# Moving one of two rounding passes of an attention angle from VectorE to ScalarE

### Which function is being tuned?

```python
def _phi(x, rf, m):                 # m = 32 features, head width 8, 16 heads
    norms_sq = jnp.sum(x * x, axis=-1, keepdims=True)
    proj = jnp.einsum('bhtd,md->bhtm', x, rf)
    scale = jnp.exp(-norms_sq * 0.5) / math.sqrt(m)
    return jnp.concatenate([jnp.cos(proj), jnp.sin(proj)], axis=-1) * scale
Qf, Kf = _phi(Q, rf, m), _phi(K, rf, m)
KV = jnp.einsum('bhnd,bhnv->bhdv', Kf, V)
QKV = jnp.einsum('bhnd,bhdv->bhnv', Qf, KV)
Z = jnp.maximum(jnp.einsum('bhnd,bhd->bhn', Qf, jnp.sum(Kf, axis=2))[..., None], 1e-06)
out = (QKV / Z).transpose(0, 2, 1, 3).reshape(B, T, D) @ wo.T
```

### Which lines change?

For unit 2 of each batch, ScalarE adds the constant 1.5 * 2^23 to the angle as it reads it from PSUM, and writes the sum to the buffer `ang`. VectorE then forms (sum - constant) - angle in one operation, where it had the rounding and the subtraction before. That is the negated remainder, so the sine of unit 2 takes the negated scale; the magnitude does not change. ScalarE's new instruction stands ahead of its unit 1. A column with the constant is filled once at the start by GpSimd.

```diff
+        round_col = sb("round_col", [P, 1])
...
+            g.memset(round_col[:, :], ROUND)
...
-                    a(dst[0], ang[r].rearrange("p (a b) -> p a b", a=2), ACT.Sin, scale=TWO_PI)
+                    a(dst[0], ang[r].rearrange("p (a b) -> p a b", a=2), ACT.Sin, scale=-TWO_PI if u == 2 else TWO_PI)
...
                 if feat:
+                    act.wait_ge(S["proj_psum"], b.k(2, 4))
+                    act.wait_ge(S["feat"], b.k(0, 4))
+                    a(ang[0].rearrange("p (a b) -> p a b", a=2), F[:, 0:2, :], ACT.Identity, bias=round_col[:, 0:1])\
+                        .then_inc(S["shifted"], 1)
                     unit(b, 1)
                     unit(b, 2)
...
-                if feat:
-                    tok = round_(b, 2)
                 if head:
                     h_tok = aggregate("h", h_tok)
                 if feat:
-                    less(2, tok)
+                    src, dst = unit_views(2)
+                    dve.wait_ge(S["shifted"], b.n())
+                    v.scalar_tensor_tensor(dst, dst, ROUND, src, ALU.subtract, ALU.subtract).then_inc(S["ang"], 1)
```

More of the change, by code:

```diff
@@ L306, in build @@
             "var_h", "rstd_h", "var_t", "rstd_t", "ax", "axt_psum", "axt", "xt_lo", "qkv_psum", "qkv_used", "nrm", "scale", "vk", "krep",
-            "proj_psum", "ang", "abs", "feat", "kvt_psum", "kvt", "kv_psum", "kvm", "num_psum", "num", "numt_psum", "att",
+            "proj_psum", "shifted", "ang", "abs", "feat", "kvt_psum", "kvt", "kv_psum", "kvm", "num_psum", "num", "numt_psum", "att",
             "attt_psum", "attt", "wo_psum", "xf", "xft_psum", "xft", "logit_psum", "logit_read", "wo_used")}
@@ L328, in run_pipeline @@
             work(Batch(0, NG + 1), head=False, feat=False, tail=False, late=True)
-        ATT_POOL, ATT_DVE = 6, 30
+        ATT_POOL, ATT_DVE = 6, 28
         A_POOL, A_DVE = 8, 62
```

### Where does the old version spend its time?

How to read it: one execution, slowest core, us unless ns; L and a number is a source line. 1 busy time by engine, 2 the same in 40 slices (tenths; PEclk the granted TensorE clock), 3 DMA queues, 4 the chain that set the end, 5 groups by cost and what they waited for, 6 DMA issues and landing times.

```text
span 819.4 us, 10932 instructions
## 1 busy us (share of the span) xinstructions
PE 508.3 (62%) x3482; PEld 397.7 (49%) x3485; DVE 472.3 (58%) x1440; ACT 349.3 (43%) x559; POOL 391.0 (48%) x449
## 2 busy tenths in 40 slices
PE   1061725630579999617889888886234877777730
PEld 1031615520369999514466555453123766666630
DVE  4758888438823434228999999982593222222217
ACT  3143658451123434217788879772120222222212
POOL 3714364333365555175455455210055677777733
PEclk9996757655579999957999999997555999999985
DMA  7000000000024343310011101000001222222129
GB/s 198 0 0 1 26 0 26 26 26 1 6 58 127 104 128 104 95 48 23 21 36 40 29 23 38 14 14 13 13 1 32 68 77 77 77 77 80 53 71 262
DMA packets 55333, 43.31 MB, mean 53 GB/s; under 512 B 6904, under 2 KB 49024, under 8 KB 55296
## 3 DMA queue, kind: packets, MB, share of 16 engines
q1 hardware_dynamic: 47104, 26.06, 11.4%
q0 software_dynamic: 8192, 16.79, 7.2%
HBM read 28.15 MB, written 14.68 MB: 52 GB/s over the span
## 4 chain that ended last, share of the span: by engine, by line
PE 30%; DVE 19%; POOL 18%; issue 17%; ACT 9%; DMA 4%; SPq 2%; POOLq 0%; DVEq 0%; ACTq 0%
PE TB L1334 11%; POOL pair L537 5%; POOL y_dram L544 4%; POOL y_in L588 4%; PE TB L1388 3%; PE F L1325 2%; PE F L1327 2%; PE F L1326 2%; DMA pair<-xf_dram,gather_idx 2%; DVE kfeat L1052 2%; PE TA L1320 2%; ACT pair L654 2%; SPq L440 1%; PE F L1453 1%; PE TA L1501 1%
## 5 line engine op out<-in xcount | busy, mean ns | idle before, releaser
L707 ACT ACTIVATE hid<-F 128x1024 f32<-128x1024 f32 x64 | 65.6, 1025 | 224.9 <-PE F L1327 224.9
L537 POOL DMA_INDIRECT pair<-xf_dram,gather_idx x128 | 122.7, 959 | 63.0 <-issue 32.3
L1334 PE MATMUL TB<-ew,hid 128*128 128x128 f32 x1024 | 128.6, 288 | 0.0
L1334 PEld LDWEIGHTS TB<-ew,hid 128*128 128x128 f32 x1024 | 126.6, 205 | 0.4 <-ACT hid L707 0.4
L849 DVE CAST xt_part<-TA 128x512 fp32r<-128x512 f32 x32 | 22.1, 692 | 130.3 <-PE TA L1320 130.3
L544 POOL DMA_INDIRECT y_dram<-pair,scatter_idx x64 | 62.6, 978 | 28.7 <-issue 18.6
L588 POOL DMA_INDIRECT y_in<-y_dram,y_idx x64 | 64.6, 1009 | 22.9 <-issue 16.5
L1325 PE MATMUL F<-xt_part,ew_part 128*128 128x512 f32 x128 | 55.0, 429 | 3.0 <-DVE xt_part L850 3.0
L1320 PE MATMUL TA<-ident,pair 128*128 128x128 f32 x128 | 23.4, 313 | 50.5 <-DMA pair<-xf_dram,gather_idx 50.5
L1327 PE MATMUL F<-xt_part,ew_part 128*128 128x512 f32 x128 | 51.9, 406 | 0.0
L1326 PE MATMUL F<-xt_part,ew_part 128*128 128x512 f32 x128 | 51.6, 403 | 0.0
(11 more groups left out here) (276 smaller groups left out, 1249.1 us busy)
## 6 DMA issues: line engine op xcount, KB each, us to landing
ew<-in_L_ffn_W SPq DMA_DIRECT2D x32, 256.0 KB, 3.4
xf_dram<-xf SPq DMA_DIRECT2D x16, 256.0 KB, 2.3
y_dram<-pair SPq DMA_DIRECT2D x16, 256.0 KB, 2.5
kfeat<-y_dram SPq DMA_DIRECT2D x16, 256.0 KB, 5.1
x_all<-in_L_attn_a_x SPq DMA_DIRECT2D x8, 256.0 KB, 4.9
pair<-xf_dram,gather_idx POOLq DMA_INDIRECT x128, 2.5
out_dram<-x_all SPq DMA_DIRECT2D x8, 256.0 KB, 4.2
y_in<-y_dram,y_idx POOLq DMA_INDIRECT x64, 2.6
```

Of the source, the lines that this page charges most:

```text
L537: g.indirect_dma_start(gathered[s][:, t, :], None, xf_dram[:, :], bass.IndirectOffsetOnAxis(gather_idx[s][:, t:t + 1], 0))\
L707: a(hid[s][:, 2 * half:2 * half + 2, :], F[:, 2 * half:2 * half + 2, :], ACT.Gelu).then_inc(eh_ready, 1)
L1334: ins = mm(dst[:, t * P:(t + 1) * P], hidden(c, t), w(c), start=(t == 0 and c == 0), stop=(t == GT - 1 and c == 3))
```

### What were the times without the change?

| | |
|---|---|
| median of 3 runs | 820.81 us (819.29 to 821.03) |
| span of the profiled execution | 819.4 us |
| TensorE matmul busy | 508.3 us (62%) |
| VectorE busy | 472.3 us (58%) |
| GpSimd busy | 391.0 us (48%) |
| ScalarE busy | 349.3 us (43%) |

### What did the forecast say?

The prediction took a loop through both VectorE and ScalarE to bound attention. Steady steps +2.9, first and last full steps -0.8, step without a head +1.05 and pipeline filling +0.5 summed to +3.6 us: 824.4 us, range 821.3 to 826.8 us.

### Faster or slower?

Run time went up by 0.85%.

The changed kernel took 827.75 us (median of 4 runs, 824.25 to 833.17) against 820.92 us of the kernel before (4 runs, 819.29 to 821.29). The ratio is 1.0085 with a 95% interval of 1.0046 to 1.0125: slower by 6.8 us. The forecast of a slower kernel held; the time lies above its range of 821.3 to 826.8 us.

The account below looks back on a forecast made before the run.

Parts of the forecast that it names:

- Slower: Whole kernel: slower by over 0.2%, chance 0.80, as VectorE and ScalarE close the same loop in attention.
- The steady steps: Four steady attention steps: ScalarE's 1.05 us pass less its 0.33 us wait, 0.7 us each, 2.9 us in all.
- The first and the last full step: First and last of six full attention steps: ScalarE waited about 1.5 us, gains some 0.4 us each, -0.8 us.
- The step without a head: Attention step where ScalarE did not wait and its key cosine lies on the chain: +1.05 us.
- The filling of the pipeline: First feature step of attention, where the pipeline fills: may add 0.5 us.
- the plain sum: All forecast terms of the attention steps added up: +3.6 us, giving 824.4 us.
- The rival: VectorE's total sets attention's steady steps: seven steps return about 0.5 us each, 817.5 us; chance of over 0.2% faster 0.08.

Follow-up runs that it names:

- its column elsewhere: The changed kernel with the new 4-byte constant column allocated behind all other tensors, so no other address moves: 825.7 us, ratio 1.0047 to the kernel before.

### Why was the prediction right in its direction and too small in its size?

**The main cause.** The new ScalarE pass of 1.13 us stands ahead of the sine and cosine of the second key unit, on a loop in which ScalarE had only 0.33 us to spare in a steady step. It costs in two ways: it delays what follows on that loop, and in some batches TensorE's clock stands at half behind it. The table has the time from the first normalisation of attention to the first Gelu of the second expert layer, and the same less what the key-value products took over 3.66 us (the first product left out), in eight traces. "Filled" has throw-away matmuls in TensorE's gap ahead of the product, six in the change and three in the other two kernels:

| kernel | stage, us | slow products | over 3.66 us each, sum | less that, us |
|---|---|---|---|---|
| before | 269.97 | 0 of 7 | 0 | 269.97 |
| the change | 276.86 | 3 of 7 | 4.89 | 271.97 |
| the change, its column elsewhere | 273.74 | 1 of 7 | 1.69 | 272.05 |
| only the ScalarE pass added | 276.97 | 3 of 7 | 4.80 | 272.17 |
| only VectorE relieved | 270.11 | 3 of 7 | 4.93 | 265.18 |
| before, filled | 273.05 | 0 of 7 | 0 | 273.05 |
| the change, filled | 273.28 | 0 of 7 | 0 | 273.28 |
| only VectorE relieved, filled | 266.52 | 0 of 7 | 0 | 266.52 |

The plain delay is 2.0 to 2.2 us by the first four rows. The subtraction is fair there: between two products of the change, a slow one added 1.68 us against the filled change (25.81 and 24.13 us from start to start). It is not for the relief alone, where a slow product put the next off by only 0.98 us; its last column is too low by over 1 us. The first product, left out, took 5.63 us before and 5.13 to 5.17 us with the pass, so the delay may be up to 0.5 us larger. The filled kernels are no clean pair in this table, because the clock stood at half elsewhere: ahead of the first late normalisation in the kernel before (61.0 us from the first normalisation, 57.9 us without fillers), and behind the last product in the change (556 to 566 us).

The rest, 1.7 us or 4.9 us by the trace, is TensorE's clock: the key-value product ran at a granted clock of 0.5 and took 5.1 to 5.4 us in place of 3.66 us. With six throw-away matmuls in the gap ahead of it all products took 3.66 us and the kernel 822.3 us in place of 827.75 us. The fillers by themselves are no gain: with three of them the kernel before took 822.5 us in place of 820.6 us. With the ScalarE pass added alone to the kernel before, it took 828.7 us: the pass, not the hand-over between two engines, is the price. In the two traces with the pass in which nothing else ran long (the pass alone, and the change with its column elsewhere) the stage explains the whole span: +7.0 of +7.3 us, and +3.8 of +3.9 us.

**What held.** "Slower", because ScalarE's new work lies on the loop and VectorE's saved work does not: right. In the trace of the change the sine of unit 2 waits for nothing and VectorE stands 0.84 us behind ScalarE's key cosine. The fused VectorE operation was put at 1.19 us and took 1.19 us.

**The steady steps** were put at +0.7 us each, 2.9 us for four. Four rounds from late normalisation to late normalisation took 96.34 us against 94.85 us: +1.5 us (with both kernels filled 96.38 against 94.86 us, the same). Three of them grew by 0.4 to 0.5 us, the one that had taken 24.06 us by 0.1 us. The wait of 0.33 us was not all there was to give back. In one such round, the time from the start of the copy ahead of the pass to the table load went from 0.62 to 1.62 us (+1.00), from the key cosine to the sine of unit 2 from 1.46 to 1.04 us (-0.42), and from that sine to the normalisation from 2.11 to 1.99 us (-0.12). The Trainium skill, "ScalarE: Activation LUTs", section "What ACT_TABLE_LOAD costs", gives a formula for an instruction with a pointer for its bias, which makes an estimate of 1.13 us for 1,024 elements, and has back-to-back instructions overlap by about 0.09 us. The trace agrees: 1.13 us long, and 1.00 us added where the two figures make 1.04 us.

**The first and the last full step** were put at -0.4 us each, from waits of ScalarE of 1.41 us (the first, which no row ahead of the forecast shows) and 1.51 us. Between the normalisations the last went from 24.58 to 23.94 us (-0.64), the first from 22.76 to 22.97 us in one trace of the change (+0.2) and to 22.41 us in the other (-0.35). **The step without a head** was put at +1.05 us; in the trace without a slow product there it took 21.43 us against 20.42 us, +1.01 us. **The filling of the pipeline** was put at +0.5 us; the two traces, of the change as it stands and with its column elsewhere, give -0.2 and +0.4 us. So the plain sum of +3.6 us was too high, at 2.0 us measured.

**The step that failed** is what the sum left out: it let ScalarE's delay run through the key-value product and treated TensorE as an engine that merely starts later. The pass lengthened TensorE's idle time ahead of the key-value product from between 1.0 and 1.5 us to between 2.1 and 2.4 us, and in three of seven batches the clock stood at half behind it. That term, 4.9 us in the trace, was zero in the forecast, and with it the time left the range, 827.75 against 826.8 us. The plain 2.0 us and these 4.9 us make the 6.8 us of the median; but the traced run is not the median one, and with the column elsewhere the term was 1.7 us. The Trainium skill, "TensorE: Matmul & The Clock Gate", section "What's actually happening", says that how many matmuls run slow at the start varies between runs of one kernel, because the hardware's view of activity does not start with the kernel. The traces show the like in mid-kernel: one slow product in one, three in another of the same program order.

**The rival**, that VectorE's total sets the step and the kernel ends at 817.5 us, fell, but not because the relief is worthless. Alone, with a VectorE pass that clips the angle in place of rounding and subtraction, it shortened the steady step from 23.65 to 23.1 us. Three slow products hid that (821.3 us), and with the gap filled it showed: 817.1 us, 3.5 us under the kernel before (820.6 us), and in the trace 266.52 against 269.97 us for the stage, again 3.5 us. That is about the size the rival gave it, seven times 0.5 us. (The clip changes the values, so what they do to the later routing is not held equal.) Behind the new pass nothing of it is left: the stage less the slow products is 272.0 us with the relief and 272.2 us without.

**What stays open.** Filling the gap removes the slow products, that is shown. That the new pass brings the clock down does not rest on single traces either: the granted clock averaged over an execution, which is on record for every run, was 0.814 to 0.818 in the four runs with the pass added alone and 0.820 to 0.831 in the 21 runs of the kernel before beside them. That the longer gap is the reason is not shown. Slow products came in 7 of 21 steps with gaps of 2.0 to 2.5 us, but also in 3 of 14 with gaps of 1.0 to 1.5 us, and with VectorE relieved alone, at the old gaps, the average clock was 0.814 to 0.820 in ten runs. Gap length does not sort the slow from the fast. The step does in part: the second batch's product was slow in all three unfilled traces with the pass and fast in both without it. The kernel before has runs up to 824.2 us too, which were not profiled. And with fillers in both, the kernel before and the change took the same (822.5 and 822.3 us), as each lost time to half clock elsewhere; the plain 2.0 us rests on traces, not on a pair of timed runs.

### What carries over to other kernels?

Before moving work to another engine, look at the path and not at the busy share: the new owner had 0.33 us to spare in a step, so a pass of 1.13 us was a loss however full the old one was. A delay of about 1 us ahead of a dense run of matmuls can cost more through TensorE's clock than by itself (4.9 against 2.0 us in one trace here), so read the granted clock of the stretch right behind each TensorE gap, in more than one trace. And a change that shows no gain may hide one (here 3.5 us) behind such slow products. Throw-away matmuls in the gap are a cheap test for it, if the trace is then read for stretches at half clock elsewhere: put into the kernel before, they cost 1.9 us.

### What did the runs show that was not expected?

- A TensorE gap of 1.2 to 1.5 us was enough to be followed by a product at half clock (5.35 us against 3.66 us), in a kernel whose step had only become 0.5 us shorter.
- In the kernel before, fillers kept the clock up where they stood, and two other stretches of TensorE then ran at half clock, among them six matmuls of the projection that took 2.79 us in place of 1.66 us.
- A slow product did not always cost what it lost: with VectorE relieved alone it ran 1.69 us longer and put the next one off by 0.98 us.
- An execution can be 5 us long for reasons outside the changed stage: the changed kernel's profiled one took 1.7 us more before attention and 3.4 us more behind it, which no other trace of its kind shows.
